# A graph layer on one core: written-out steps become loops on the engines, group joins move to the end of the edges

## The chip, the cores and the metric

The kernel runs on one core of a Trainium2 chip. The metric is the device time of one execution in microseconds (us). Three runs of the kernel before gave 1439.54, 1440.35 and 1447.51 us; the median is 1440.35.

## The reference, cut to what matters

There are N = 100000 nodes with 128 features, and E = 50000 edges sorted by `dst` (dst is 100000 times the square of a uniform number, so low nodes have more edges); `ED` is 64.

```python
deg = max(count of dst per node, 1)
edge_weight = (deg[src] * deg[dst]) ** -0.5
edge_msg = relu(edge_attr @ W1e + b1e) @ W2e + b2e
messages = (x[src] + edge_msg) * edge_weight[:, None]
agg = segment_sum(messages, dst, n)
combined = (1 + gin_eps) * x + agg
h = relu(combined @ W1n + b1n) @ W2n + b2n
out = h + x
out = out * rsqrt(mean(out * out) + 1.19e-07) * rms_w
result = layernorm(x + out)
```

## The kernel before, in words

**Edges.** The edges stand in 7 groups (G), each of 128 partitions with 56 edges in a row (GT = 56). One column of 128 edges, one per partition, is a tile t, from 0 to 391 (T = 392); four tiles are a batch, so there are 98 batches. Group r = 0 holds the edges with the highest dst, r = 6 those with the lowest. In the first stage (lines 909 to 934 and their like) the degrees are counted with one-hot matmuls; this stage alone runs as short loops on the engines (`run`, lines 373 to 381: 2 batches in a body, the wait values and columns worked out in registers).

Then come the edge batches, written out one by one. PE (`edge_step`, line 1266) turns the edge attributes, does the two matmuls of the edge MLP and looks up degrees by matmul (`pick_counts`). DVE (line 1053) picks the degrees (line 1018), forms the messages (line 1050) and adds up runs of equal dst along a partition (`sum_tile`, line 1041). ACT scales the messages (line 775) and the sums (line 789) and stores the sums to DRAM (`sums_scratch`, `store_sums`, line 747). The last tile of each group is not stored but kept in `tails`: a run of equal dst can go on in the next partition, so PE adds the tails of equal dst with a matmul (`join_tails`, line 1262), ACT scales them into `joined` (`join_scale`, line 755).

**POOL's list.** POOL issues indirect DMAs one by one. 392 gathers bring x[src] into `xs` (line 604; 40 batches of buffers, so gather of batch b waits for the message of batch b - 40). 385 scatters write the reloaded sums to `agg_scratch` (line 627), tile after tile; a tile with t % 56 = 55 has none. Blocks of 14 tiles are reloaded ahead by `refill` (line 608). From batch 46 on, 150 scatters (BESIDE) are spread between the gathers; the rest follows. `join(r)` (line 636) adds the joined tails of group r to `agg_scratch` and raises `fin_added` by 16. It is called in `scatter` at t = 56(r+1) + 6 for r = 0 to 5, and at the end for r = 6.

**Nodes.** The nodes go in 49 blocks of 2048 rows from the highest node down, four steps a block, 196 steps. SP loads x of a block (`load_x`, line 538; 3 buffers) and agg of a block (`load_sums`, line 542; 3 buffers):

```python
joins = sp.value_load(waits_i[0:1, i:i + 1], min_val=1, max_val=16 * G)
need(sp, cT_done, (i - AR + 1) * SPB)
sp.wait_ge(fin_added, joins)
sp.dma_start(ag[:, (i + 1) % AR, :, :], in_group_order(agg_d, i))...
```

`waits_i` is worked out on DVE (lines 1000 to 1009): for block i it is 16 times the number of groups whose last dst is at or above the block's first row. PE (line 1300) transposes x and agg into one bank (lines 1317 and 1321), multiplies with W1n and W2n (lines 1328 and 1308). DVE adds x (res, line 1137), ACT squares (line 837) and takes the root (line 813), DVE forms the product with rms_w (line 1156), z, the layer norm's statistics (line 1164), and the end result is z scaled and shifted (`finish`, line 1120, line 696, line 846). For the first 84 steps (ALONE = 21 blocks) DVE does z with four instructions (line 1190) and finishes three of four tiles itself; from then on POOL does the product x times rms (xsc, line 684) and the finishing (line 696), and DVE forms z with one instruction (line 1195).

The order on each engine is the order of these written-out steps; engines wait for each other through semaphores (`need` and `wait_ge`). All instructions of an engine run in order.

Of the kernel before, what the change touches and what calls it, by code (L numbers as in the profile page):

```python
# [5 lines left out]
class Count:  # L6


    def __init__(self, i, per, base, first=1):
        self.i, self.per, self.base, self.first = i, per, base, first  # L10

    def __add__(self, k):
        return Count(self.i, self.per, self.base + k, self.first)

    def __sub__(self, k):
        return Count(self.i, self.per, self.base - k, self.first)

    def __mul__(self, k):
        return Count(self.i, self.per * k, self.base * k, self.first)

    def value(self):
        return self.i * self.per + self.base if self.base >= 0 else self.i * self.per - -self.base


def build(nc, x, src, dst, edge_attr, W1n, b1n, W2n, b2n, W1e, b1e, W2e, b2e, gin_eps, rms_w, out):
# [3 lines left out]
    i32 = mybir.dt.int32  # L29
# [24 lines left out]
    XS = 40  # L54
# [8 lines left out]
    RB = 14  # L63
    RELOADS = T // RB
    PER_GROUP = GT // RB
# [17 lines left out]
    XR, AR = 3, 3  # L83
# [3 lines left out]
    ALONE = 21  # L87
    SPLIT = BLOCKS - 4
    SA = ALONE * SPB
# [5 lines left out]
    sums_d = nc.dram_tensor("sums_scratch", (RELOADS * P * RB, D), f32)  # L95

    with ExitStack() as ctx:
# [58 lines left out]
        tails = sb("tails", [P, G, D])  # L156
# [8 lines left out]
        src_x = sb("src_x", [P, T], i32)  # L165
        dst_x = sb("dst_x", [P, G, GT + 2], i32)
        dst_hi = sb("dst_hi", [P, T])
        dst_step = sb("dst_step", [P, T])
        src_lo = sb("src_lo", [P, T])
# [13 lines left out]
        dst_f = sb("dst_f", [P, G, GT + 2])  # L183
        gidx_i = sb("gidx_i", [P, G, GT], i32)
        length = sb("length", [P, T])
# [122 lines left out]
        xs_in = sems("xs_in", XS)  # L308
# [20 lines left out]
        scattered = sems("scattered", 2)  # L329
        fin_summed = sem("fin_summed")  # L330
# [27 lines left out]
        on_pool = sem("on_pool")  # L358
        on_act = sem("on_act")
        on_dve = sem("on_dve")  # L360
# [6 lines left out]
        def need(eng, s, value):  # L367
            if isinstance(value, Count):
                assert value.per * value.first + value.base > 0
# [31 lines left out]
        def plain(b):  # L401
            return TB - 1 if b % GB == GB - 1 else TB

        def spills(b):

            j = min(RB - b * TB % RB, plain(b))
            return [(0, j), (j, plain(b) - j)] if j < plain(b) else [(0, j)]

        def spilled(s, batches):
            return 16 * sum(len(spills(b)) for b in range(s, batches, SR))  # L410
# [4 lines left out]
        def late(B):  # L415
            return B >= BLOCKS - 2

        def scaled_steps(n, lag, near):
            if n < STEPS + 4:
                return [n - lag] if 0 <= n - lag < STEPS else []  # L420

            def reached(i):
                return min(STEPS + 4 - lag + 2 * (i - STEPS - 4), i - near)

            return list(range(reached(n), min(reached(n + 1), STEPS)))

        def pool_tiles(B):
            return () if B < ALONE or B == BLOCKS - 1 else (0, 1, 2) if B < SPLIT else (0, 1)

        def act_tiles(B):  # L430
            return (2, 3) if SPLIT <= B < BLOCKS - 2 or B == BLOCKS - 1 else (3,)

        def dve_tiles(B):
            return (0, 1, 2) if B < ALONE else (2,) if B == BLOCKS - 2 else (0, 1) if B == BLOCKS - 1 else ()

        def pool_steps(m):
            return sum(1 for i in range(m) if pool_tiles(i // SPB))

        def dve_steps(m):
            return sum(1 for i in range(m) if dve_tiles(i // SPB))  # L440

        def place(m):
            B = m // SPB
            return B, B % XR, (B + 1) % AR, m % SPB * TB

        def store_step(eng, k):
            B, o, c = BLOCKS - 1, (BLOCKS - 1) % OR, k * TB
            eng.wait_ge(on_dve, dve_steps(B * SPB + k + 1))
# [6 lines left out]
        def _(sp):  # L455
# [47 lines left out]
            def edge_loads(c):  # L503
# [8 lines left out]
                if r < G - 1:  # L512
                    rows(0, P, 0)
                else:
                    rows(PAD_P + 1, PAD_P + 113, 0)
                    rows(PAD_P + 113, P, 0)
                    skip = max(PAD_K - k, 0)
                    assert skip in (0, EB * TB)
                    if not skip:
                        rows(PAD_P, PAD_P + 1, 0)  # L520
# [29 lines left out]
            sp.wait_ge(msg_ready, XS + XS)  # L550
            for i in range(XR):
# [5 lines left out]
            for i in range(BLOCKS + OUT_LAG):  # L557
# [8 lines left out]
                elif C >= 0:  # L566
                    need(sp, on_pool, pool_steps((C + 1) * SPB))
                    sp.wait_ge(on_act, (C + 1) * SPB)
                    need(sp, on_dve, dve_steps((C + 1) * SPB))
# [6 lines left out]
        def _(pool):  # L576
# [14 lines left out]
            def gather(b):  # L591
# [8 lines left out]
                if b * TB == GT:  # L600
                    pool.wait_ge(src_rest, 16 * SRC_REST)
                for j in range(TB):
# [3 lines left out]
                                            ).then_inc(xs_in[b % XS], 16)  # L606

            def refill(q):
                for s in range(SR):
                    pool.wait_ge(stored[s], spilled(s, -(-(q + 1) * RB // TB)))  # L610
                need(pool, scattered[q % 2], 16 * sent(q))
                n = of_block(q)
                pool.dma_start(reload[:, q % 2, 0:n, :].rearrange("p t d -> p (t d)"),
                               bass.AP(sums_d, q * P * RB * D, [[RB * D, P], [1, n * D]])).then_inc(reloaded[q % 2], 16)

            def of_block(q):
                return RB - (q % PER_GROUP == PER_GROUP - 1)

            def sent(q):
                return sum(of_block(k) for k in range(q % 2, q, 2)) if q > 0 else 0  # L620

            def scatter(t):
# [10 lines left out]
                if t % GT == FIN_LAG and t > GT:  # L633
                    join(t // GT - 1)

            def join(r):
                for s in range(2):
                    pool.wait_ge(scattered[s], 16 * sent((r + 1) * PER_GROUP + s))
# [23 lines left out]
            BEFORE, BESIDE = 6, 150  # L662
# [10 lines left out]
            for t in range(BESIDE, T):  # L673
                scatter(t)
            join(G - 1)

            def node_step(n):
                m, s = n - 6, (n - 6) % 4
                if SA <= m < STEPS:
                    B, xsl, _, h = place(m)  # L680
                    pool.wait_ge(rms_ready, m + 1)
                    need(pool, z_ready, m - 1)
                    for j in range(TB):
                        last = pool.tensor_scalar(xsc[:, s % 2, j, :], xn[:, xsl, h + j, :], rms[:, s, j:j + 1], 1.0,  # L684
                                                  ALU.mult, ALU.mult)
                    last.then_inc(xsc_ready, 1)
                for m in scaled_steps(n, 18, 15):
                    v, B, o, h = m % ZR, m // SPB, m // SPB % OR, m % SPB * TB
                    tiles = pool_tiles(B)
                    if tiles:  # L690
                        if h == 0:
                            pool.wait_ge(mean_ready, B + 1)
                            pool.wait_ge(rstd_ready, B + 1)
                            need(pool, out_sent[o], B // OR * 16)
                        for j in tiles:
                            last = pool.tensor_scalar(on[:, o, h + j, :], z[:, v, j, :],  # L696
                                                      neg_mean[:, v // SPB, h + j:h + j + 1],
                                                      rstd[:, v // SPB, h + j:h + j + 1], ALU.add, ALU.mult)
                        last.then_inc(on_pool, 1)

            for n in range(SA, STEPS + 15):
                node_step(n)

        @block.scalar
        def _(act):
# [24 lines left out]
            def count_step(b, u):  # L730
                s = u % 2
                need(act, counted, b - 1)
                for j in range(TB):
                    act.activation(steps[:, s, j, :], iota_h[:, 0:P], ACT.Sign,
                                   bias=dst_step[:, bass.ds(at(b * TB + j), 1)]).then_inc(steps_ready, 1)

            run(act, BATCHES, 2, count_step)
# [4 lines left out]
            def take_inputs(b):  # L742
                act.wait_ge(eaT_done, b + 1)
                need(act, h_done, b - 1)
                act.activation(eaT[:, b % 2, :], ps[2][0:ED, :], ACT.Copy).then_inc(eaT_ready, 1)

            def store_sums(b):
# [608 lines left out]
```

## Time and profile before

| what | value |
|---|---|
| median of three runs | 1440.35 us |
| profiled execution: time / span | 1444.59 / 1442.8 us |
| instructions | 31691 |
| busy: PE | 1270.9 us (88%) |
| busy: DVE | 1314.2 us (91%) |
| busy: ACT | 1069.3 us (74%) |
| busy: POOL | 1114.7 us (77%) |
| mean granted TensorE clock | 0.952 |
| HBM | 232 GB/s over the span |

The span goes from the first to the last instruction; the time has about 1.8 us around it. A busy share is an average over stages; which engine is full changes from stage to stage. POOL's instructions are mostly DMA issues, some 1 us each with 0.3 us between them.

### The profile page before, as it was taken

Reading aid. Unit: us, or ns where it says so; the run is one execution under the profiler, and the core shown is the slowest. Engines: PE = TensorE matmul, PEld = TensorE weight load, DVE = VectorE, ACT = ScalarE, POOL = GpSimd, SP = SyncE. Lnnn points to the kernel's source line nnn. Section 1 sums busy time; section 2 is a strip of 40 time slices with the busy share of each in tenths; the row PEclk is TensorE's granted clock in tenths of the full one; section 3 lists DMA queues with packets and bytes.
Section 4 is the critical chain, followed back from the end, with each engine's and each line's share of the span. In section 5 each row is a group of like instructions: output and inputs, shape, how many; then the busy total and the mean of one; then the engine's idle time right before and its main releaser. Section 6 shows DMA issues by size and latency. Waiting matters only on the chain. (4 is left out here: it accounts for less than half of the span.)

```text
span 1442.8 us, 31691 instructions
## 1 busy us (share of the span) xinstructions
PE 1270.9 (88%) x7569; PEld 863.8 (60%) x7569; DVE 1314.2 (91%) x4495; ACT 1069.3 (74%) x3893; POOL 1114.7 (77%) x1593
## 2 busy tenths in 40 slices
PE   5999299999999999999978878788776899999993
PEld 2555156566565666656556666566554677777772
DVE  8999879989898989898949999999977999999998
ACT  5999136666666666666678777777765899999997
POOL 7777777677777777777777677776774799999897
PEclk9999689999999999999989999999997999999996
DMA  8999835545555455555657777777863777777764
GB/s 318 378 381 376 320 91 161 179 142 175 171 161 170 152 159 166 171 168 182 222 176 264 257 241 284 277 260 251 279 246 104 255 264 261 264 265 263 263 235 170
DMA packets 89004, 329.10 MB, mean 228 GB/s; under 512 B 22086, under 2 KB 29044, under 8 KB 63774
## 3 DMA queue, kind: packets, MB, share of 16 engines
q1 hardware_dynamic: 41516, 232.44, 44.9%
q0 software_dynamic: 29904, 69.02, 15.3%
q10 hardware_dynamic: 17426, 25.88, 5.2%
q8 instruction: 56, 0.92, 0.3%
q14 instruction: 102, 0.84, 0.2%
HBM read 181.41 MB, written 153.50 MB: 232 GB/s over the span
## 5 line engine op out<-in xcount | busy, mean ns | idle before, releaser
L627 POOL DMA_INDIRECT agg_scratch<-reload,sca_i x385 | 398.4, 1035 | 138.3 <-issue 127.9
L604 POOL DMA_INDIRECT xs<-in_x,src_x x392 | 389.1, 992 | 121.5 <-issue 114.6
L1249 PE MATMUL bank<-table,picks 128*128 128x391 f16 x1568 | 296.7, 331 | 0.0
L1018 DVE SCALAR_TENSOR_TENSOR picked<-iota_h,src_hi,bank 128x391 f16<-128x391 f16 x392 | 241.5, 617 | 33.7 <-PE bank L1249 32.8
L1308 PEld LDWEIGHTS bank<-w2n,hn 128*128 128x128 f32 x1568 | 211.8, 196 | 71.6 <-issue 65.5
L837 ACT ACTIVATE squares<-res 128x128 f32<-128x128 f32 x784 | 230.4, 298 | 25.0 <-DVE res L1137 24.9
L1328 PE MATMUL bank<-cT,w1n 128*128 128x512 f32 x392 | 212.4, 625 | 0.1
L1308 PE MATMUL bank<-w2n,hn 128*128 128x128 f32 x1568 | 211.6, 279 | 0.0
L1249 PEld LDWEIGHTS bank<-table,picks 128*128 128x128 f16 x1568 | 154.6, 99 | 86.3 <-issue 2.7
L766 ACT ACTIVATE he<-bank,b1e_c 128x512 f32<-128x512 f32 x98 | 67.3, 687 | 181.1 <-PE bank L1272 181.1
L684 POOL TENSOR_SCALAR xsc<-xn,rms 128x128 f32<-128x128 f32 x448 | 160.2, 386 | 52.3 <-DVE z L1195 49.0
L1317 PE MATMUL bank<-ident,xn 128*128 128x128 f32 x784 | 126.2, 286 | 75.5 <-DMA xn<-in_x 75.2
L1164 DVE BATCH_NORM_STATS2 stats<-z 128x6 f32<-128x128 f32 x784 | 169.8, 280 | 0.0
L1137 DVE TENSOR_TENSOR res<-bank,xn 128x512 f32<-128x512 f32 x196 | 134.7, 687 | 29.9 <-PE bank L1308 27.8
L824 ACT ACTIVATE hn<-bank,b1n_c 128x512 f32<-128x512 f32 x196 | 133.7, 682 | 23.8 <-PE bank L1328 23.4
L837 ACT ACTIVATION_READ_ACCUMULATOR squares<-res 128x1 f32 x784 | 149.2, 190 | 0.0
L1317 PEld LDWEIGHTS bank<-ident,xn 128*128 128x128 f32 x784 | 94.3, 146 | 84.4 <-DMA xn<-in_x 83.8
L696 POOL TENSOR_SCALAR on<-z,neg_mean,rstd 128x128 f32<-128x128 f32 x312 | 136.7, 448 | 0.3 <-issue 0.3
L1227 PE MATMUL bank<-oh_hi,steps 128*128 128x512 f16 x392 | 133.4, 383 | 1.1 <-DVE oh_hi L913 0.8
L1041 DVE SCALAR_TENSOR_TENSOR sums<-sums,cont,weights 128x128 f32<-128x128 f32 x378 | 132.4, 350 | 1.8 <-ACT scaled L789 1.1
L913 DVE TENSOR_SCALAR oh_hi<-iota_h,dst_hi 128x782 f16<-128x782 f16 x392 | 132.3, 419 | 1.3 <-PE bank L1228 1.3
L819 ACT ACTIVATE cT<-bank 128x512 f32<-128x512 f32 x196 | 113.9, 581 | 23.8 <-PE bank L1321 23.6
(168 smaller groups left out, 2452.2 us busy)
## 6 DMA issues: line engine op xcount, KB each, us to landing
xn<-in_x SPq DMA_DIRECT2D x49, 1024.0 KB, 6.3
ag<-agg_scratch SPq DMA_DIRECT2D x49, 1024.0 KB
agg_scratch<-zeros SPq DMA_DIRECT2D x48, 1024.0 KB
out<-on SPq DMA_DIRECT2D x48, 1024.0 KB, 7.9
sums_scratch<-scaled ACTq DMA_DIRECT2D x77, 256.0 KB, 2.3
reload<-sums_scratch POOLq DMA_DIRECT2D x21, 896.0 KB
lowq<-src_low_scratch SPq DMA_DIRECT2D x24, 512.0 KB, 4.6
ea<-in_edge_attr SPq DMA_DIRECT2D x42, 256.0 KB
```

The source lines that it names most:

```text
L604: pool.indirect_dma_start(out=xs[:, b % XS, j, :], out_offset=None, in_=x, in_offset=bass.IndirectOffsetOnAxis(ap=src_x[:, t:t + 1], axis= ...
L627: pool.indirect_dma_start(out=agg_rows, out_offset=bass.IndirectOffsetOnAxis(ap=sca_i[:, t:t + 1], axis=0), in_=reload[:, q % 2, c, :], in ...
L684: last = pool.tensor_scalar(xsc[:, s % 2, j, :], xn[:, xsl, h + j, :], rms[:, s, j:j + 1], 1.0, ALU.mult, ALU.mult)
L696: last = pool.tensor_scalar(on[:, o, h + j, :], z[:, v, j, :], neg_mean[:, v // SPB, h + j:h + j + 1], rstd[:, v // SPB, h + j:h + j + 1], ...
L837: last = act.activation(squares[:, s % 2, j, :], res[:, s, j, :], ACT.Square, accum_out=ssq[:, m // SPB % 4, s * TB + j:s * TB + j + 1])
L1018: return dve.scalar_tensor_tensor(picked[:, j, :], iota_h[:, 0:PICK], src_hi[:, b * TB + j:b * TB + j + 1], ps[COUNTS[j]][:, 0:PICK], ALU. ...
L1137: dve.tensor_tensor(res[:, s, :, :].rearrange("p j d -> p (j d)"), ps[4 + s % 2][:, :], xn[:, xsl, h:h + TB, :].rearrange("p j d -> p (j d)"),
L1164: last = dve.bn_stats(stats[:, (v // SPB) % 2, (v % SPB) * TB + j, :], z[:, v, j, :])
L1249: last = pe.matmul(ps[COUNTS[tile]][:, 0:PICK], picks[:, b % 2, c, tile * P:(tile + 1) * P], table[:, c, d, :], start=c == 0 and d == 0, s ...
L1308: last = pe.matmul(ps[4 + s][:, j * P:(j + 1) * P], hn[:, s, j * P:(j + 1) * P], w2n[:, :], start=False, stop=j == TB - 1)
L1317: pe.matmul(ps[s][:, j * P:(j + 1) * P], xn[:, xsl, h + j, :], ident[:, :], is_transpose=True, start=j == 0, stop=False)
L1328: pe.matmul(ps[2 + s][:, :], w1n[:, :], cT[:, s, :], start=True, stop=True).then_inc(hn_done, 1)
```

## The change

It touches four things.

1. **Loops.** Edge and node steps run as loops on PE, ACT, DVE and POOL (`eng.Fori`), with the first and last steps still written out. A body has 8 edge batches or 16 node steps (ROUND). In a body, step numbers are `Count` values: each wait value and each column of a table is worked out in a register. Rounds: edges 11 each on PE, ACT and DVE; nodes 11 on PE, 10 on ACT, 3 and then 7 on DVE, 7 on POOL. The counting loops stay, with their first batches written out.
2. **Tails and joins.** All tiles of a group, the last too, are summed and stored alike, a batch with one DMA; reload blocks are 16 tiles. SP reads the tails of groups 0 to 5 back from DRAM with one DMA, after the batches of those groups are stored; PE joins them after its last edge matmul, ACT scales them in its last edge steps. POOL's joins 0 to 3 stand after scatters 300 to 303, joins 4 and 5 after 310 and 366, join 6 at the end as before. The 150 early scatters begin at batch 50 in place of 46.
3. **Handover.** POOL begins xsc with node step n = 82 (product m = 75) and finishing with m = 64 in that same step; DVE finishes up to there.
4. **Buffers.** x and agg of a block have 4 buffers in place of 3; SP waits for the zeroed agg and for the stored sums before it loads x. Gathers use 8 semaphores in place of 40, each gather waiting for the landing of the one 8 batches before.

```diff
-    RB = 14
-    RELOADS = T // RB
-    PER_GROUP = GT // RB
+    RB = 4 * TB
+    RELOADS = -(-T // RB)
+    EARLY = 4
...
-    XR, AR = 3, 3
+    XR, AR = 4, 4
...
-    ALONE = 21
     SPLIT = BLOCKS - 4
-    SA = ALONE * SPB
+    LONE, ROUND = 34, SPB * XR
+    BOTH = LONE + 3 * ROUND
+    SA, SF = BOTH - 7, BOTH - 18
...
-        def run(eng, total, unroll, step, peel=0):
-            rounds = total // unroll - peel
-            for n in range(unroll):
-                step(n, n % unroll)
-            with eng.Fori(1, rounds) as i:
-                for u in range(unroll):
+        def run(eng, first, rounds, unroll, step):
+            with eng.Fori(0, rounds) as i:
+                for u in range(first, first + unroll):
                     step(Count(i, unroll, u), u)
-            for n in range(rounds * unroll, total):
-                step(n, n % unroll)
+            return first + rounds * unroll
+        def apart(eng, passed):
+            eng.sem_inc(passed, 1)
+        def live(n, total):
+            return not isinstance(n, int) or 0 <= n < total
+        def column(a, t):
+            return a[:, bass.ds(at(t), 1)]
...
+            for s in range(SR):
+                sp.wait_ge(stored[s], stores(s, (G - 1) * GB))
+            sp.dma_start(tails[:, :, :], bass.AP(sums_d, ((GB - 1) * P * TB + TB - 1) * D,
+                                                 [[TB * D, P], [GB * P * TB * D, G - 1], [1, D]])).then_inc(tails_in, 16)
...
-                joins = sp.value_load(waits_i[0:1, i:i + 1], min_val=1, max_val=16 * G)
+                joins = sp.value_load(waits_i[0:1, i:i + 1], min_val=16, max_val=16 * G)
                 need(sp, cT_done, (i - AR + 1) * SPB)
                 sp.wait_ge(fin_added, joins)
...
+                need(pool, xs_in[b % XF], b // XF * 16 * TB)
...
-                if t % GT == FIN_LAG and t > GT:
-                    join(t // GT - 1)
...
-            BEFORE, BESIDE = 6, 150
+            BEFORE, BESIDE, EARLY_AT = 10, 150, 300
...
             for t in range(BESIDE, T):
                 scatter(t)
+                for r in range(G - 1):
+                    if t == (EARLY_AT + r if r < EARLY else (r + 1) * GT + 30):
+                        join(r)
             join(G - 1)
...
-            for n in range(SA, STEPS + 15):
-                node_step(n)
+            node_step(BOTH - 1, BOTH - 1)
+            pool.wait_ge(mean_ready, SF // SPB + 1)
+            pool.wait_ge(rstd_ready, SF // SPB + 1)
+            pool.wait_ge(on_main, SF)
+            for n in range(run(pool, BOTH, 7, ROUND, node_step), STEPS + 15):
+                node_step(n, n)
...
-            for b in range(BATCHES + 6):
-                edge_step(b)
-            join_scale(G - 1)
+            for b in range(9):
+                edge_step(b, b)
+            for b in range(run(act, 9, 11, 8, edge_step), BATCHES + 6):
+                edge_step(b, b)
+                if b == BATCHES:
+                    act.wait_ge(fin_summed, EARLY)
+                    for r in range(EARLY):
+                        join_scale(r, ps[2], r)
...
-                return dve.scalar_tensor_tensor(picked[:, j, :], iota_h[:, 0:PICK],
-                                                src_hi[:, b * TB + j:b * TB + j + 1], ps[COUNTS[j]][:, 0:PICK],
-                                                ALU.is_equal, ALU.mult, accum_out=deg[:, b % DR, j:j + 1])
+                return dve.scalar_tensor_tensor(picked[:, j, :], iota_h[:, 0:PICK], column(src_hi, b * TB + j),
+                                                ps[COUNTS[j]][:, 0:PICK], ALU.is_equal, ALU.mult,
+                                                accum_out=deg[:, u % DR, j:j + 1])
...
+            for b in range(10):
+                edge_step(b, b, (b - 2) % XS)
+            with dve.Fori(0, 11) as i:
+                slot = nc.s_assert_within((i + 1) * XF - ((i + 1) * 13 >> 6) * XS, 0, XS - XF,
...
+                for u in range(10, 10 + XF):
+                    edge_step(Count(i, XF, u), u, slot + (u - 10))
+            for b in range(10 + 11 * XF, BATCHES + 4):
+                edge_step(b, b, (b - 2) % XS)
...
-            for n in range(STEPS + 16):
-                node_step(n)
+            for n in range(LONE):
+                node_step(n, n)
+            run(dve, LONE, (BOTH - LONE) // ROUND, ROUND, node_step)
+            for n in range(run(dve, BOTH, 7, ROUND, node_step), STEPS + 16):
+                node_step(n, n)
...
-            for b in range(BATCHES + 1):
-                edge_step(b)
-            join_tails(G - 1)
+            for b in range(8):
+                edge_step(b, b)
+            for b in range(run(pe, 8, 11, 8, edge_step), BATCHES + 1):
+                edge_step(b, b)
+                if b == BATCHES - 1:
+                    pe.wait_ge(tails_in, 16)
+                    for r in range(EARLY):
+                        join_tails(r, ps[2], r, tails[:, r, :])
...
-            for n in range(STEPS + 4):
-                node_step(n)
+            for n in range(8):
+                node_step(n, n)
+            for n in range(run(pe, 8, 11, ROUND, node_step), STEPS + 4):
+                node_step(n, n)
```

## Rows read from the trace of the kernel before

**Rows 1.** The span in 40 equal slices, busy share of each in tenths.

```profile
POOL 7777777677777777777777677776774799999897
```

**Rows 2.** Busy by stage: stretch, its length, each engine's busy us (instructions), PEclk, DMA, GB/s.

```profile
198.00:731.00 533.00, 517.11 (x2972) 316.07 (x2970) 472.35 (x1637) 349.57 (x1066) 405.24 (x413) 0.99 0.54 168
731.00:1091.00 360.00, 288.77 (x1740) 220.14 (x1739) 331.34 (x1248) 262.14 (x1072) 267.06 (x269) 0.92 0.71 250
1091.00:1443.00 352.00, 308.66 (x1986) 240.00 (x1986) 330.26 (x1083) 322.02 (x1345) 291.40 (x750) 0.95 0.67 239
```

**Rows 3.** Scatters of line 627 by stretch: POOL's busy us (instructions), PEclk, DMA, GB/s.

```profile
0.00:728.70 728.70, 150.35 (x148) 0.97 0.63 212
728.70:949.80 221.10, 153.93 (x147) 0.93 0.72 252
```

**Rows 4.** Instructions of line 641, the joins: durations ns, first and last start us.

```profile
L641 POOL DMA_INDIRECT agg_scratch<-joined,fin_i x7: 1586/1592/1610, 453.3 to 1085.8; - x7
```

**Rows 5.** DVE's products of line 1156 by stretch, columns as in rows 3.

```profile
748.40:1036.50 288.10, 50.60 (x75) 0.93 0.73 257
1036.50:1130.70 94.20, 14.40 (x21) 0.87 0.55 193
1130.70:1428.00 297.30, 67.56 (x99) 0.98 0.70 249
```

**Rows 6.** Who waited for whom, whole span: us in total, times, longest us.

```profile
DVE z L1195 <- POOL xsc L684: 14.0, 1, 14.0
...
POOL agg_scratch L627 <- DMA reload<-sums_scratch: 8.8, 3, 4.4
...
POOL xs L604 <- DVE msg L1050: 2.1, 7, 0.3
```

**Rows 7.** The chain that ended last, in order: start us, us, what.

```profile
1143.38 0.89 PE bank L1308 x8
...
1146.22 0.89 PE bank L1308 x8
...
1312.11 6.00 DMA xn<-in_x
```

**Rows 8.** Timeline at the end of the edges: start us, us, engine, line, operation.

```profile
725.80 0.69 DVE L1050 TENSOR_TENSOR msg<-bank,xs 128x512 f32<-128x512 f32 x1 [4.10 <-DMA xs<-in_x,src_x]
...
731.86 0.87 PEld L1321 LDWEIGHTS bank<-ident,ag 128*128 128x128 f32 x4
```

**Rows 9.** Timeline of POOL's scatters, three places.

```profile
260.90 1.08 POOL L627 DMA_INDIRECT agg_scratch<-reload,sca_i  x1 [6.14 <-issue]
...
728.75 0.98 POOL L627 DMA_INDIRECT agg_scratch<-reload,sca_i  x1 [0.30 <-issue]
...
949.84 0.98 POOL L627 DMA_INDIRECT agg_scratch<-reload,sca_i  x1 [0.31 <-issue]
```

**Rows 10.** DMA queues and issues (KB each, median us to landing).

```profile
q8 instruction: 56, 0.92, 0.3%
...
xn<-in_x SPq DMA_DIRECT2D x49, 1024.0 KB, 6.3
...
sums_scratch<-scaled ACTq DMA_DIRECT2D x77, 256.0 KB, 2.3
...
xs<-in_x,src_x POOLq DMA_INDIRECT x392, 3.5
```

**Rows 11.** Counting loops, lines 377 and 913: durations ns min/median/max, starts us; last row idle us.

```profile
L377 DVEq COMPARE_BRANCH  x48: 50/56/72, 22.1 to 148.5; - x48
...
L377 PEldq COMPARE_BRANCH  x47: 76/208/231, 22.9 to 146.8; - x47
...
L377 DVEq ALU_OP  x48: 40/40/52, 22.0 to 148.4; - x48
...
L913 DVEq FUSED_REGOPS  x384: 57/57/65, 19.0 to 148.2; - x192
...
  PE bank L1228: 1.3, 2
```

More of the change, by code:

```diff
@@ L399, in runs_of, with stores, scatters @@
             return bass.AP(edges.tensor, at_edge, [[GT, rows], [1, n]])
[L401 to L410, printed above, removed]
+        def stores(s, batches):
+            return 16 * len(range(s, batches, SR))
+        def scatters(q):
+            return sum(t % GT < GT - 1 for k in range(q % 2, q, 2) for t in range(k * RB, min((k + 1) * RB, T)))
         def in_group_order(a, i):
@@ L514, in edge_loads @@
                 else:
[L515 to L520, printed above, removed]
+                    assert PAD_K == EB * TB
+                    rows(PAD_P + (k == 0), P, 0)
             sp.wait_ge(low_out, 16)
@@ L550, in _ @@
             sp.wait_ge(msg_ready, XS + XS)
+            for k in range(ZERO_AHEAD):
+                sp.wait_ge(agg_zeroed[k], 16 * len(range(k, ZERO_DMAS, ZERO_AHEAD)))
             for i in range(XR):
@@ L605, in gather @@
                                             in_offset=bass.IndirectOffsetOnAxis(ap=src_x[:, t:t + 1], axis=0)
-                                            ).then_inc(xs_in[b % XS], 16)
+                                            ).then_inc(xs_in[b % XF], 16)
             def refill(q):
+                batches = min((q + 1) * RB, T) // TB
                 for s in range(SR):
[L610 to L620, printed above, removed]
+                    pool.wait_ge(stored[s], stores(s, batches))
+                need(pool, scattered[q % 2], 16 * scatters(q))
+                n = batches - q * RB // TB
+                pool.dma_start(reload[:, q % 2, 0:n * TB, :].rearrange("p (b j) d -> p b (j d)", j=TB),
+                               bass.AP(sums_d, q * P * RB * D, [[TB * D, P], [P * TB * D, n], [1, TB * D]])
+                               ).then_inc(reloaded[q % 2], 16)
             def scatter(t):
@@ L683, in node_step @@
                     for j in range(TB):
-                        last = pool.tensor_scalar(xsc[:, s % 2, j, :], xn[:, xsl, h + j, :], rms[:, s, j:j + 1], 1.0,
+                        last = pool.tensor_scalar(xsc[:, w % 2, j, :], xn[:, xsl, h + j, :], rms[:, w % 4, j:j + 1], 1.0,
                                                   ALU.mult, ALU.mult)
                     last.then_inc(xsc_ready, 1)
[L687 to L699, printed above, removed]
@@ L834, in node_step @@
+                k, c = (n - 14) // SPB, (u - 14) // SPB
+                if u % SPB == 2 and late(k) and k < BLOCKS:
+                    root_variance(k, c)
+                m, w = n - 5, u - 5
+                if live(m, STEPS):
+                    s = w % 4
+                    act.wait_ge(res_ready, at(m + 1))
                     if s == 0:
@@ L849, in node_step @@
                     last.then_inc(on_act, 1)
-            for n in range(STEPS + 16):
-                node_step(n)
+            for n in range(36):
+                node_step(n, n)
+            for n in range(run(act, 36, 10, ROUND, node_step), STEPS + 16):
+                node_step(n, n)
             for k in range(SPB // 2, SPB):
@@ L942, in _ @@
             pick_column(0, 1).then_inc(picks_ready, 1)
+            dve.memset(groups(cont[:, :])[:, :, 0], 0.0)
+            dve.memset(sums[:, 1, TB - 1, :], 0.0)
             dve.wait_ge(cnt_parted, 1)
@@ L1043, in sum_tile @@
[L1043 to L1054 removed]
+                need(dve, summed, b * TB + j)
@@ L1113, in set_variance, with chain @@
                                          ALU.mult, ALU.add).then_inc(variance_ready, 1)
-            def chain(n, lag, phase, of_late, operation):
+            def chain(n, u, lag, phase, of_late, operation):
                 k = (n - lag) // SPB
-                if n % SPB == phase and 0 <= k < BLOCKS and late(k) == of_late:
-                    operation(k)
-            def finish(m):
-                v, B, o, h = m % ZR, m // SPB, m // SPB % OR, m % SPB * TB
-                dve.wait_ge(rstd_ready, B + 1)
-                dve.wait_ge(mean_ready, B + 1)
-                need(dve, out_sent[o], B // OR * 16)
-                for j in dve_tiles(B):
+                if u % SPB == phase and live(k, BLOCKS) and late(k) == of_late:
+                    operation(k, (u - lag) // SPB)
@@ L1130, in node_step @@
-            def node_step(n):
-                m, s = n - 4, (n - 4) % RR
-                if 0 <= m < STEPS:
-                    _, xsl, _, h = place(m)
-                    dve.wait_ge(o_done, m + 1)
+                last.then_inc(finished, 1)
+            def node_step(n, u):
+                both = u >= BOTH
+                m, s = n - 4, (u - 4) % RR
+                if live(m, STEPS):
+                    _, xsl, _, h = place(m, u - 4)
+                    dve.wait_ge(o_done, at(m + 1))
@@ new lines, in node_step @@
+                chain(n, u, 14, 2, False, sum_parts)
+                chain(n, u, 15, 3, False, set_variance)
+                k, c = (n - 17) // SPB, (u - 17) // SPB
+                if u % SPB == 1 and live(k, BLOCKS) and not late(k):
+                    invert_spread(k, c)
+                    if isinstance(k, int) and k == BLOCKS - 3:
+                        set_offset(k, c)
+                k, c = (n - 18) // SPB, (u - 18) // SPB
+                if u % SPB == 2 and live(k, BLOCKS) and not late(k) and not (isinstance(k, int) and k == BLOCKS - 3):
+                    set_offset(k, c)
@@ new lines, in node_step @@
+                chain(n, u, 12, 0, True, part_means)
+                chain(n, u, 14, 2, True, invert_spread)
+                m, w = n - 7, u - 7
+                v, s = w % ZR, w % 4
+                if live(m, STEPS):
+                    _, xsl, _, h = place(m, w)
+                    dve.wait_ge(q_ready, at(m + 1))
+                    need(dve, on_act, m - ZR + 1)
+                    if both:
+                        need(dve, on_main, m - ZR + 1)
+                        dve.wait_ge(xsc_ready, at(m - SA + 1))
+                        dve.tensor_tensor(z[:, v, :, :].rearrange("p j d -> p (j d)"), ps[7][:, :],
+                                          xsc[:, w % 2, :, :].rearrange("p j d -> p (j d)"), ALU.add).then_inc(z_ready, 1)
+                    else:
+                        dve.wait_ge(rms_ready, at(m + 1))
@@ L1197, in node_step @@
-                chain(n, 12, 0, True, sum_parts)
-                m = n - 18
-                if 0 <= m < SA:
-                    finish(m)
-                m = n - 16
-                if (BLOCKS - 2) * SPB <= m < STEPS:
-                    finish(m)
-            for n in range(STEPS + 16):
-                node_step(n)
+                chain(n, u, 12, 0, True, sum_parts)
+                if live(n - 18, STEPS) and not both:
+                    finish(n - 18, u - 18, (0, 1, 2), on_main)
+                m = n - 16
@@ L1230, in count_step @@
                 last.then_inc(counted, 1)
-            run(pe, BATCHES, 2, count_step, peel=1)
+            for b in range(2):
+                count_step(b, b)
+            for b in range(run(pe, 2, BATCHES // 2 - 2, 2, count_step), BATCHES):
+                count_step(b, b)
             pe.wait_ge(step_set, 6)
```

534 lines of the change are left out of this document (263 added, 271 removed).

## Prediction

> **What bounds the kernel now.** I read the slices first [rows 1], then busy times by stage [rows 2]. Four stages show. Until 198 us the degrees are counted. From 198 to 731 the edge batches run and PE is the bound (517.1 busy of 533, against DVE's 472.4). From 731 to 1091 DVE does the node steps almost alone while POOL still sends scatters. From 1091 POOL shares the node steps.
>
> POOL has hardly an idle slice until the joins are out, the last at 1085.8 [rows 1, 4]. It issues 392 gathers and 385 scatters, one every 1.3 us, and reaches scatter 150 only as the edges end: 148 scatters have started by 728.7 us and 295 by 949.8 [rows 3]. So POOL is a long chain of its own, and only its small outputs are needed early: join 0 was issued at 453.3 us [rows 4].
>
> The node steps are counted by the DVE product of line 1156 [rows 5]: 75 of them take 748.4 to 1036.5 us, 3.84 us each. The 21 around the handover take 94.2 us, 4.49 each, with 14.0 us of DVE waiting for POOL's first xsc [rows 6]. The last 99 take 297.3 us, 3.00 each. In that last stage the chain of waits comes back to the same link once per block: z of an old block frees the xn buffer, the load takes 6.0 us, PE goes on [rows 7]. The sums in agg are there in time: the first ag transposes start at 731.86, 6 us after the last message of the edges [rows 8].
>
> **The change, part by part.** The sum is made against the profiled execution, span 1442.8 us, time 1444.59.
>
> *The joins (the large term).* Before, POOL issued join r during the scatters at t = 56(r+1)+6. After, joins 0 to 3 stand at t = 300 to 303. What waits for join 0 is not the end but the start of the node stage: load_sums(0) on SP waits for fin_added of at least 16, which join 0 alone gives; the block has at least one group, since its first row, 97952, is below the last edge's dst. Behind that wait on SP lie load_sums(1), every later xn and ag load and every store. PE's first node step transposes xn and then waits for that ag, in order, so ACT and DVE have nothing either.
>
> When does POOL get to t = 300? It sends no scatter where t % 56 = 55, so this is its 296th. In the trace of before that is the one at 949.84, and join 0 would stand one issue later, at 951.1 [rows 9]. After, POOL gets there a little sooner. Up to t = 150 (728.75 before) it loses two joins of about 2 us (1.59 each [rows 4] and the issue) and the 6.1 us before its first scatter [rows 9], since refill(0) now comes four batches later: about 717. From 150 to 300 the trace took 221 us. Of this are three joins and stalls of up to 4.4 us for a reload that shared the DMA queues with node blocks [rows 6, 9]; those blocks now wait. Undisturbed, one scatter takes 1.29 (0.98 and 0.30 issue): 147 x 1.29 = 190, and nine refills of about 0.9 us make 198. So join 0 is issued at 717 + 198 = 915. It executes (1.6) and lands (a gather: 3.5, in the issue table), then 1 MB of ag lands (xn: 6.3) [rows 4, 10]: about 927 against 731.86. **Start of the node steps: +195 us.** Bounds: +187 if the refills hide (8 us), +230 if it keeps the 951.1 of before (951.1 + 11.4 - 731.9).
>
> What hid the joins was the position, two to six groups ahead of need. Joins 1 to 6 cost nothing: group 1 is first needed at block 12 (dst of edge 42831, about 73,400 by the square law), some 190 us after the new start, and POOL ends its list before.
>
> *The end of the edges.* Tails now go through DRAM and are joined by PE after the last batch, ACT scales behind it, SP waits for the stored sums before it loads xn. All of it takes a few DMA trips of 2.3 to 6.3 us [rows 10] near 731 us, in a stretch that now waits until 927: no cost. The cover gone, it would be some 10 us.
>
> *Edge loops.* DVE gets 9 register columns and at most some 16 register waits per batch. A column's register operation took 57 ns on DVE in the counting loop, an addition 40 [rows 11]. If nothing hid them that is 9 x 0.057 + 16 x 0.04 = 1.15 us on 4.82 (472.4 / 98); from below 0, as the counting loop shows: 384 of them, and DVE idle only 1.3 us in 392 instructions of that line [rows 11]. Whichever: the edges may last until about 915, (915 - 198) / 98 = 7.3 us a batch against 5.44 now. Cost: none, except that gathers of batches 40 to 49 follow the edges closely (2.1 us of waiting now [rows 6]); slower edges move POOL by up to 10 us, inside the +230.
>
> *POOL joins earlier.* DVE is alone for 75 products in place of 84, and POOL's finishing starts in the same step as its xsc, so DVE has no leftovers. POOL has been idle since about 1050 when step 82 comes, so DVE doesn't wait. The 21 products around the handover take 21 x 3.00 = 63.1 in place of 94.2: **-31 us**. The first 75 stay at 3.84: DVE is full there, and POOL's idleness doesn't help it.
>
> *XR, AR 4 in place of 3.* This cuts the link of 6 us per block in the last stage [rows 7]. What is late next is PE, whose undisturbed step is 2.84 us (1143.38 to 1146.22 [rows 7]). The 121 joint steps gain between 0 and 0.16 each, 0 to 19 us; DVE and ACT are over 90% busy too [rows 2], so I take the middle: **-9 us**.
>
> *Node loops.* Per step DVE has about 13 waits, so some 10 additions of 40 ns: unhidden 0.4 x 196 = 78 us, fully hidden 0; the nearest row is the counting loop, nearly all hidden, and I take 0.05 a step, 10 us. The loops go back to their start 8 times on DVE, 10 on PE, 9 on ACT. Rows give 0.06 us (DVE) and 0.21 (PE) for bodies of a few tens of instructions [rows 11]. These bodies are some hundreds. From above I take one code packet (queue 8: 0.3% of 16 engines' 1442.8 us over 56 packets, 1.2 us each) and a landing of 2.3 [rows 10]: 3.5 us. The middle for DVE, 8 x 1.8, is 15 us. **+25 us** together, bounds 0 to 106.
>
> A rule speaks against the loops here. The Trainium skill (Runtime: NRT & Kernel Launch, Instruction fetch mechanics) says that a taken branch to code outside the two blocks held stalls until the block is fetched. The branches of before are too short to show it; if it holds on DVE, ACT and PE alike, it is the second rival.
>
> *Sum.* 1442.8 + 195 - 31 - 9 + 25 = 1622.8 span; with the 1.8 us around it 1624.6. The profiled execution stands 4.2 above the median of the runs (1440.35): **1620 us**.
>
> **The rivals.**
>
> 1. *The edges become later than POOL's t = 300.* POOL then waits in join 0 with 91 scatters behind it. For: 9 columns and 16 waits, and back edges every 8 batches. Against: it needs over 7.3 us a batch, and my unhidden bound is 4.82 + 1.15 + 3.5 / 8 = 6.4. At 8 us a batch the edges end near 982 + 10, 65 later than the 927 less ag's 6: about 1690.
>
> 2. *Back edges reload code on each of three engines,* at different steps, and the two-deep buffers pass each stall on: 27 x 3.5 = 95 in place of 15: 1700. For: PE, DVE and ACT are all over 85% busy in the last stage [rows 2], no one can make up for another. Against: the stalls may fall together.
>
> 3. *The node start is not held (not slower).* The place is load_sums(0): if its ag were loaded near 731 as before, +195 falls away and the rest stands: 1425, or 1400 with free loops. It decides at a start less than some 20 us late, so join 0 by about 740. For: POOL is only at scatter 150 then and the list could run ahead if gathers were cheaper. Against: 784 issues at 1.25 to 1.29 us each, with nothing in the change that shortens one. Even if every node step then ran at PE's 2.84, 927 + 196 x 2.84 is 1484: no gain in the steps makes up for the start.
>
> **How the numbers follow.** Forecast 0.76 with a range of its own from 1577 (+187, -19 and free loops) to 1665; edges late 0.08, code reloads 0.12, start not held 0.04. The range to 1715 takes in both slow rivals. A difference under 0.5% (7 us) can't be told from none here. Faster 0.03, same 0.02, slower 0.95.
>
> **What would show it.** Right: PE, DVE and ACT idle from about 735 to 925 with POOL alone busy; the first join near 915; PE's first ag transposes waiting for the ag load; from there 75 steps of 3.8 to 4 us and 121 of about 3. POOL idle between its last join, near 1050, and step 82, near 1230. The code reload shows as gaps of 1 us or more every 16 steps on one engine. Wrong: ag transposes before 800 us, or edge batches over 7.3 us.

## The result and the profile after

The changed kernel takes 1594.76 us (median of 10 runs, 1593.86 to 1595.34) against 1440.3 for the kernel before, ratio 1.1065, 95% interval 1.1035 to 1.1096: slower by 154 us. Its profiled execution has a span of 1594.1 us, 151.3 longer than before. The forecast was 1620.

The 40 slices of the changed kernel, busy tenths (a slice is 39.9 us):

```profile
PE   6998499999999999990000059888788999999993
...
DVE  8999889999999999991000029999999999999998
...
POOL 7777777777777777777777757760000899999997
PEclk9999699999999999995555579999999999999997
```

PE and DVE stand still in slices 19 to 23, from about 730 us, while POOL goes on as before; then POOL rests in slices 28 to 31 (its row answers to [rows 1]). TensorE's granted clock stands at the lower of its levels, 1.2 of 2.4 GHz, while PE has nothing to do. Three of the longest waits of the whole span (us in total, times, longest):

```profile
DVE res L1173 <- PE bank L1352: 220.9, 5, 214.2
...
PEld bank L1365 <- DMA ag<-agg_scratch: 205.4, 1, 205.4
...
POOL xsc L700 <- DVE z L1231: 157.2, 1, 157.2
```

Before, the ag transposes waited for nothing [rows 8]. Now PE's first one waits 205.4 us for the load of ag, DVE's first res behind it (220.9 in five waits, nearly all in one), and POOL later waits 157.2 us for step 82. The timeline where that wait ends shows what released it (start, us, engine, line, operation):

```profile
923.22 0.98 POOL L637 DMA_INDIRECT agg_scratch<-reload,sca_i  x1 [0.30 <-issue]
924.50 1.62 POOL L652 DMA_INDIRECT agg_scratch<-joined,fin_i  x1 [0.30 <-issue]
...
928.33 14.18 SPq L557 DMA_DIRECT2D ag<-agg_scratch  x5
...
933.28 0.72 PEld L1365 LDWEIGHTS bank<-ident,ag 128*128 128x128 f32 x4 [205.38 <-DMA ag<-agg_scratch]
```

The scatter at 923.22 is the 296th, t = 300; join 0 follows, 3.8 us behind its start SP issues the ag loads, and PE starts 5.0 us after that. Scatters by stretch, as in [rows 3], and DVE's products by stretch, as in [rows 5]:

```profile
0.00:725.70 725.70, 149.63 (x148) 0.97 0.62 211
725.70:923.20 197.50, 144.60 (x147) 0.50 0.29 93
```

```profile
951.00:1241.20 290.20, 50.65 (x75) 0.96 0.56 205
1241.20:1300.00 58.80, 14.29 (x21) 1.00 0.70 268
1300.00:1580.00 280.00, 67.49 (x99) 0.99 0.68 259
```

POOL needs 197.5 us from t = 150 to 300, with 0.29 of the DMA engines busy, in place of 221.1 us at 0.72. The products take 3.87, 2.80 and 2.83 us each in the three stretches, in place of 3.84, 4.49 and 3.00.

### The profile page after: what moved, and what is told of

The parts are those of the page before. It is cut to its first block, busy times and chain, and to the rows that moved or that the text cites. A ratio compares the mean times of both kernels' runs of the same rounds, so it can differ in the third digit from the quotient of the medians.

```text
span 1594.1 us, 34782 instructions
## 1 busy us (share of the span) xinstructions
PE 1261.2 (79%) x7569; PEld 853.3 (54%) x7569; DVE 1304.1 (82%) x4413; ACT 1066.2 (67%) x3900; POOL 1142.1 (72%) x1686
## 4 chain that ended last, share of the span: by engine, by line
POOL 29%; DVE 23%; PE 22%; issue 17%; DMA 5%; DVEq 1%; POOLq 1%; ACT 0%; ACTq 0%
POOL xs L618 15%; POOL agg_scratch L637 14%; PE bank L1352 7%; PE bank L1374 7%; DVE z L1231 5%; DVE oh_hi L937 5%; DMA reload<-sums_scratch 4%; PE bank L1365 3%; PE bank L1361 3%; DVE on L1162 3%; DVE xsc L1193 3%; DVE stats L1200 3%; DVE res L1173 2%; PE bank L1348 2%; DMA agg_scratch<-reload,sca_i 1%
## 5 line engine op out<-in xcount | busy, mean ns | idle before, releaser
L637 POOL DMA_INDIRECT agg_scratch<-reload,sca_i x385 | 386.9, 1005 | 124.4 <-issue 110.3
L1173 DVE TENSOR_TENSOR res<-bank,xn 128x512 f32<-128x512 f32 x196 | 134.0, 683 | 224.3 <-PE bank L1352 220.9
L700 POOL TENSOR_SCALAR xsc<-xn,rms 128x128 f32<-128x128 f32 x484 | 171.6, 372 | 176.5 <-DVE z L1231 157.2
L1365 PE MATMUL bank<-ident,ag 128*128 128x128 f32 x784 | 119.9, 276 | 205.0 <-DMA ag<-agg_scratch 205.0
L841 ACT ACTIVATE cT<-bank 128x512 f32<-128x512 f32 x196 | 132.6, 677 | 208.4 <-PE bank L1365 208.4
L860 ACT ACTIVATE squares<-res 128x128 f32<-128x128 f32 x784 | 250.8, 401 | 29.2 <-DVE res L1173 29.2
L1365 PEld LDWEIGHTS bank<-ident,ag 128*128 128x128 f32 x784 | 94.1, 143 | 205.4 <-DMA ag<-agg_scratch 205.4
L860 ACT ACTIVATION_READ_ACCUMULATOR squares<-res 128x1 f32 x784 | 201.9, 294 | 0.0
L713 POOL TENSOR_SCALAR on<-z,neg_mean,rstd 128x128 f32<-128x128 f32 x372 | 161.3, 443 | 0.0
L846 ACT ACTIVATE hn<-bank,b1n_c 128x512 f32<-128x512 f32 x196 | 151.5, 773 | 3.6 <-PE bank L1374 3.6
L1064 DVE SCALAR_TENSOR_TENSOR sums<-sums,cont,weights 128x128 f32<-128x128 f32 x392 | 137.7, 351 | 14.6 <-issue 6.1
```

The lines of the kernel that those rows point to most:

```text
L637: pool.indirect_dma_start(out=agg_rows, out_offset=bass.IndirectOffsetOnAxis(ap=sca_i[:, t:t + 1], axis=0), in_=reload[:, q % 2, c, :], in ...
L700: last = pool.tensor_scalar(xsc[:, w % 2, j, :], xn[:, xsl, h + j, :], rms[:, w % 4, j:j + 1], 1.0, ALU.mult, ALU.mult)
L860: last = act.activation(squares[:, s % 2, j, :], res[:, s, j, :], ACT.Square, accum_out=ssq[:, w // SPB % 4, s * TB + j:s * TB + j + 1])
L1173: dve.tensor_tensor(res[:, s, :, :].rearrange("p j d -> p (j d)"), ps[4 + s % 2][:, :], xn[:, xsl, h:h + TB, :].rearrange("p j d -> p (j d)"),
L1365: last = pe.matmul(ps[s][:, j * P:(j + 1) * P], ag[:, asl, h + j, :], ident[:, :], is_transpose=True, start=False, stop=j == TB - 1)
```

## The experiments

**1. Early joins.** The changed kernel with its first four joins put where the scaled tails are ready:

```diff
-                    if t == (EARLY_AT + r if r < EARLY else (r + 1) * GT + 30):
+                    if t == ((150, 151, 176, 232)[r] if r < EARLY else (r + 1) * GT + 30):
```

> The changed kernel with joins 0 to 3 at scatters 150, 151, 176 and 232 in place of 300 to 303, all else alike. Theory (the start of the node steps is held by join 0): the first ag transposes come at about 736 us, near 197 earlier; the product of step 75 comes at about 1044, but POOL ends its list only at 1077 to 1090, so DVE waits for it some 30 to 45 us; time 1420 to 1440, below the kernel before. Rival (the loops themselves cost the time, the wait for ag only stands in for it): over 1550.

Measured: 1436.91 us (1435.45 to 1437.75), 0.9965 of the kernel before (0.9936 to 0.9994): 0.35% apart, well under 2%. Join 0 and PE's first ag transposes in the timeline:

```profile
725.66 1.05 POOL L637 DMA_INDIRECT agg_scratch<-reload,sca_i  x1 [0.30 <-issue]
727.02 1.61 POOL L652 DMA_INDIRECT agg_scratch<-joined,fin_i  x1 [0.30 <-issue]
```

```profile
735.44 1.12 PE L1365 MATMUL bank<-ident,ag 128*128 128x128 f32 x4 [6.72 <-DMA ag<-agg_scratch]
```

What DVE then waits for at the handover (us in total, times, longest):

```profile
DVE z L1226 <- POOL xsc L700: 34.8, 1, 34.8
```

The place of four joins moves the time by 158 us. All loops, the tails through DRAM and the register work are still in it. The theory's 1420 to 1440 holds, the rival's 1550 does not.

**2. Late joins alone, in the kernel before.**

```diff
-                if t % GT == FIN_LAG and t > GT:
-                    join(t // GT - 1)
+                for r in range(G - 1):
+                    if t == (300 + r if r < 4 else (r + 1) * GT + 30):
+                        join(r)
```

> The kernel before, written-out steps and all, with its joins 0 to 3 at scatters 300 to 303, join 4 at 310, join 5 at 366. Theory (held start): the node steps begin near 930 to 960 us and the time is 1615 to 1650, above the changed kernel by what its earlier handover and its buffers give (20 to 55). Rival (loops or the way of the tails cost it): under 1480.

Measured: 1633.08 us (1627.62 to 1634.85), ratio 1.1335 (1.1267 to 1.1403). Its wait for ag, and its 21 products at the handover (columns as in [rows 5]):

```profile
PEld bank L1322 <- DMA ag<-agg_scratch: 202.9, 1, 202.9
```

```profile
1238.70:1317.60 78.90, 15.22 (x21) 0.94 0.58 201
```

Written-out steps with late joins wait for ag as the loops do, 202.9 us. The position of the joins is enough for the loss and, by the first run, needed for it. The other parts of the change together are then worth 1633.1 - 1594.8 = 38 us of gain.

**3. Three buffers again.** The changed kernel, loads paced as with three buffers (and only three xn blocks loaded ahead):

```diff
-                need(sp, z_ready, (i - XR + 1) * SPB)
+                need(sp, z_ready, (i - 3 + 1) * SPB)
...
-                need(sp, cT_done, (i - AR + 1) * SPB)
+                need(sp, cT_done, (i - 3 + 1) * SPB)
```

> The changed kernel, but xn and ag of a block are loaded only when the block three earlier is done with, as with three buffers. Theory (the fourth buffer took the 6 us load out of the chain of the shared steps): the shared steps go back from 2.82 to about 3.0 us, time 1610 to 1620. Rival (the loops made the shared steps shorter): within 5 us of 1595.

Measured: 1625.3 us (1622.67 to 1625.45). The last 99 products:

```profile
1307.00:1609.60 302.60, 67.64 (x99) 0.99 0.68 243
```

They take 3.06 us each, against 2.83. The direction is the theory's; the loss, 30.5 us, is over the 15 to 25 that were expected. It doesn't lie in these 99 alone (22.6 us): the 21 products before them take 66.7 us, from 1240.39 to 1307.10, against 58.9. Why the last 99 take some 4.6 us more than in the kernel before (298.0), which had three buffers too, isn't shown.

**4. Only xn paced as with three buffers** (the first of the two lines above, and three xn blocks loaded ahead).

> The changed kernel with only the xn loads paced as with three buffers; ag keeps four. Theory (the link in the chain is z to xn load to PE): all of the loss of the run with both, 1620 to 1626. Rival (agg's load, behind the same SP queue, is the link): within 5 us of 1595.

Measured: 1626.98 us (1626.68 to 1628.03). Its last 99 products, and three links of its chain of waits (start, us, what):

```profile
1308.60:1610.90 302.30, 67.57 (x99) 0.99 0.68 243
```

```profile
1406.19 6.31 DMA xn<-in_x
1412.55 0.66 PE bank L1361 x4
...
1418.60 6.46 DMA xn<-in_x
```

The loss is all there with xn alone, 1 us over the top of what was expected. The chain is again z, load, PE, once per block of 12.4 us, as in [rows 7]. With four xn buffers it is gone: the chain of the changed kernel from 1400 to 1450 us holds instructions of PE alone. Its busy times from 1310 to 1570 us (PE, PEld, DVE, ACT, POOL) show PE, DVE and ACT full, each over 258 of 260 us:

```profile
1310.00:1570.00 260.00, 258.94 (x1727) 204.16 (x1726) 258.10 (x848) 260.00 (x1122) 247.43 (x642) 1.00 0.69 263
```

**5. Node steps written out.** The changed kernel with the node loops on PE, ACT, DVE and POOL turned into written-out steps:

```diff
+        def written(eng, first, rounds, unroll, step):
+            for n in range(first, first + rounds * unroll):
+                step(n, n)
+            return first + rounds * unroll
...
-            for n in range(run(pe, 8, 11, ROUND, node_step), STEPS + 4):
+            for n in range(written(pe, 8, 11, ROUND, node_step), STEPS + 4):
```

> The changed kernel with its node steps written out again on PE, ACT, DVE and POOL; edge and counting loops stay. Theory (register work and back edges are hidden): within 5 us of 1595. Rival (25 us of the forecast were put on them; code reloads would make it 95): 10 to 95 us faster.

Measured: 1593.38 us (1592.63 to 1594.88), 1.4 us under the changed kernel, whose runs go from 1593.86 to 1595.34, so the two overlap. With the joins late, the node loops cost next to nothing; run 6 shows where some of the 1.4 us can lie.

**6. Bodies of 32 node steps.**

```diff
-            for n in range(run(dve, BOTH, 7, ROUND, node_step), STEPS + 16):
+            for n in range(run(dve, BOTH, 3, 2 * ROUND, node_step), STEPS + 16):
...
-            for n in range(run(act, 36, 10, ROUND, node_step), STEPS + 16):
+            for n in range(run(act, 36, 5, 2 * ROUND, node_step), STEPS + 16):
...
-            for n in range(run(pe, 8, 11, ROUND, node_step), STEPS + 4):
+            for n in range(run(pe, 8, 5, 2 * ROUND, node_step), STEPS + 4):
```

> The changed kernel with bodies of 32 node steps in place of 16: DVE's shared loop (3 rounds, about 525 instructions), ACT's loop (5 rounds, about 560) and PE's (5 rounds, about 715). The bodies of the changed kernel, 260 to 360 instructions, went back without a gap. Theory (code is fetched ahead and a back edge is free whatever its length): within 4 us of 1595, and no gap behind the branches. Rival (a body of over 512 instructions has to be fetched again at each of the 2 back edges on DVE and 4 on ACT): gaps of 1 to 3.5 us there, 3 to 15 us slower.

Measured: 1599.73 us (1599.41 to 1601.22), 5.0 us slower. In the changed kernel the branches take what they took in the counting loop [rows 11] (duration ns min/median/max):

```profile
L385 ACTq COMPARE_BRANCH  x69: 40/45/54, 21.9 to 1560.4; - x69
...
L385 PEldq COMPARE_BRANCH  x69: 76/208/231, 23.3 to 1526.9; - x69
...
L385 DVEq COMPARE_BRANCH  x58: 50/56/72, 22.4 to 1556.4; - x58
```

With the long bodies DVE stops behind each of its two back edges (branches at 1328.07 and 1422.22 us): it works off what is queued, z the last, and then stands, with nothing that the profile shows releasing it:

```profile
1328.86 0.62 DVE L1226 TENSOR_TENSOR z<-bank,xsc 128x512 f32<-128x512 f32 x1
1333.68 0.69 DVE L1173 TENSOR_TENSOR res<-bank,xn 128x512 f32<-128x512 f32 x1 [4.20 <-issue]
```

```profile
1427.98 0.69 DVE L1173 TENSOR_TENSOR res<-bank,xn 128x512 f32<-128x512 f32 x1 [4.35 <-issue]
```

The changed kernel has this gap too, only shorter, behind both back edges of DVE's first node loop (branches at 1109.3 and 1173.8 us; gaps of 0.70 and 0.71). With the joins early (run 1) the same loop stands for 2.40 and 2.43 us, in run 8 once for 3.31. The first gap of the changed kernel and of run 1:

```profile
1112.32 0.69 DVE L1173 TENSOR_TENSOR res<-bank,xn 128x512 f32<-128x512 f32 x1 [0.70 <-issue]
```

```profile
916.35 0.69 DVE L1173 TENSOR_TENSOR res<-bank,xn 128x512 f32<-128x512 f32 x1 [2.40 <-issue]
```

Counted in the trace from branch to branch, a body of this first loop has some 330 instructions, one of DVE's shared loop 263, and with 32 steps 503. Behind the back edges at 263 DVE has no gap. So both the theory and the expectation's "without a gap" fell: the back edge is free at 263 and costs DVE 0.7 to 3.3 us at 330 and 4.2 and 4.35 us at 503. The rival's gaps came, for DVE alone and below the 512 instructions that it named; ACT's and PE's long bodies (some 557 and 710 instructions) show no gap behind their shared-stage branches that the short ones don't show too.

That DVE waits for its code is argued, not shown. Code packets of the changed kernel, and of this one:

```profile
q14 instruction: 51, 0.42, 0.1%
q8 instruction: 11, 0.18, 0.0%
```

```profile
q14 instruction: 93, 0.76, 0.2%
q8 instruction: 16, 0.26, 0.1%
```

These are 47 more, but the number alone tells nothing: the written-out steps of run 5 fetched 115 packets and show no such gap. What speaks for code is the place: between the branch and the end of each of the gaps above one packet of queue 14 moves, and from 1284.2 to 1290 us, behind a branch of the 263, none.

**7. Handover at step 66,** joins late as they are:

```diff
-    BOTH = LONE + 3 * ROUND
+    BOTH = LONE + 2 * ROUND
...
-            for n in range(run(pool, BOTH, 7, ROUND, node_step), STEPS + 15):
+            for n in range(run(pool, BOTH, 8, ROUND, node_step), STEPS + 15):
```

DVE's shared loop gets 8 rounds in place of 7 as well.

> The changed kernel, joins late as they are, with POOL taking over at step 66 in place of 82. POOL is free from 1079 us and step 66 comes near 1186. Theory (a lone step costs 4.0, a shared one 2.83, and nothing else hangs on the handover): 16 x 1.19 = 19 us faster, 1574 to 1578. Rival (the shared steps are bound by something that the lone ones prepare, so steps are only shifted): within 5 us of 1595.

Measured: 1575.54 us (1575.35 to 1576.42), 19.2 us faster, as the theory has it. Its last 120 products, 2.83 us each:

```profile
1220.00:1559.40 339.40, 81.68 (x120) 0.99 0.69 262
```

**8. Early joins and handover at step 90.** From the first run:

```diff
-    LONE, ROUND = 34, SPB * XR
+    LONE, ROUND = 42, SPB * XR
...
-            for n in range(run(dve, BOTH, 7, ROUND, node_step), STEPS + 16):
+            for n in range(run(dve, BOTH, 6, ROUND, node_step), STEPS + 16):
```

POOL's shared loop gets 6 rounds as well.

> Early joins as in the first of these runs, and POOL takes over at step 90 in place of 82 (the lone loop starts at 42, six shared rounds). In the first run DVE waited 34.8 us for POOL at the handover. Theory: 8 more lone steps of 4.09 fill that wait, the product of step 83 comes at about 1080, just as POOL is free, and 112 shared steps of 2.83 and 14 us follow: 1410 to 1418. Rival (the shared steps are slower when POOL has not rested, or the wait comes back in another form): 1425 to 1440.

Measured: 1415.08 us (1411.5 to 1423.03), ratio 0.9851 (0.9814 to 0.9888): 11% below the changed kernel and 1.5% below the kernel before, a small difference but one whose interval lies clear of 1. The median is in the theory's 1410 to 1418; two of the six runs lie above it (1420.28 and 1423.03). The slices of its profiled execution (span 1409.8):

```profile
PE   5999389999999999999949888878788999999992
...
DVE  8999979999999999999947999999999999999998
...
POOL 7777777677777777777776777777778999999997
```

The hole is gone on PE and DVE, and POOL has no rest: the step where it takes over fits the end of its list again.

## Why the prediction was right, and where its sizes were off

The mechanism was right: load_sums(0) waits for join 0, and behind it SP, PE, ACT and DVE. Runs 1 and 2 show it from both sides. The sum was 28.7 us too large against the span: the start came 6.4 us later than forecast, the other three terms together 35.1 lower. Its terms, from the products and the first ag transposes of both traces:

| term | forecast | measured |
|---|---|---|
| start of the node steps | +195 | 933.28 - 731.86 = +201.4 |
| loops: start to first product, 75 lone steps | +25 | (17.2 - 15.4) + (290.8 - 289.2) = +3.4 |
| 21 products at the handover | -31 | 58.9 - 94.3 = -35.4 |
| buffers, on the last 99 products | -9 | 279.9 - 298.0 = -18.1 |
| all | +180 | +151.3 |

*Join 0.* Forecast at 915, measured at 924.5. From t = 150 to 300 the 198 us that were worked out came as 197.5 (with ten refills of 0.83, where nine of 0.9 were put). The part that failed is the one before: POOL was to be at t = 150 at 717 (728.75 less two joins of 2 and 6.1 is rather 718.7) and was there at 725.7, 3 us before its old time. "The 6.1 us before its first scatter" did not go. In POOL's waits up to 726 us it stands as 6.3 us for the reload:

```profile
POOL agg_scratch L637 <- DMA reload<-sums_scratch: 6.6, 2, 6.3
```

refill(0) is issued right ahead of scatter 0, so scatter 0 waits for the landing wherever the pair stands in the list. Moving it by four batches moved the wait with it. The landing after the join was 8.8 us in place of 11.4.

*The end of the edges.* Forecast: no cost under the wait. It was hidden; with the wait gone (run 1) the first ag transposes come at 735.44, 3.6 us later than before, where some 10 were put.

*Edge loops.* The last message comes at 721.83 (725.80 before), batches take 5.40 us in place of 5.46 between the 10th and the 90th message. Up to 7.3 would have been hidden. The first rival needed that and did not come. (Its price had a slip: 982 + 10 is 71 later than 927 less 6, not 65.)

*Node loops.* The 25 us were the largest miss: register operations and back edges were to be partly seen, and 3.4 us were. Of these 1.8 lie before the first product and 1.4 are the two gaps of 0.70 and 0.71 behind DVE's back edges (run 6); the 75 steps without the gaps take 289.4 us, against 289.2 in the kernel before. So DVE's register work was hidden, and the middle of 1.8 us for a back edge, which had no row at this length, was too much for six of DVE's eight and more than the other two cost here. The second rival had gaps on three engines; they came on DVE alone, and small. The rule of the Trainium skill that stood behind it (Runtime: NRT & Kernel Launch, Instruction fetch mechanics: a taken branch to code outside the two blocks held waits for its fetch) can be read in DVE's rows: no gap at 263 instructions, 0.70 at 330, 4.2 at 503. Which blocks a body touches no trace shows, and ACT's rows, no gap at some 557, don't bear it out.

*Buffers.* The load went out of the chain, and PE's undisturbed 2.84 us [rows 7], named as the upper end, is what came: 2.83. DVE and ACT, over 90% busy before, could go along until they too were full (run 4), so half was the wrong choice. Undone, the fourth xn buffer costs 30 to 32 us (runs 3 and 4), more than the forecast's ceiling of 19.

*Handover.* The -31 took steps of 3.00; at 2.80 it is -35.4. That the two are so close is partly chance, as three things share the 35.4. By the late start alone the 94.3 us fall to 78.9 (run 2, with the old handover): POOL is through with its list, and DVE's 14.0 us of waiting for it [rows 6] go. With the earlier handover and three buffers they are 66.7 (run 3), and the fourth buffer gives the last 7.8. (Runs 2 and 3 differ in more than this, so the shares are near values.) So handover and late start together gave 27.6 of the 31, and the buffers 7.8 + 18.1 = 25.9 where 9 were put. POOL's last join stood at 1077.2 instead of near 1050, still long before the first shared product at 1241.2. Run 7 gives the price of a lone step against a shared one by itself: 19.2 / 16 = 1.2 us.

## What to carry to other kernels

When a change moves a small transfer in the list of an engine that issues in order, look for whoever waits for it at the start of the next stage, and count the list's issues up to the new place: 147 scatters of 1.3 us, 197.5 us with their refills, make up nearly all of the 201.4 us by which the node steps started late. A parameter such as the handover step was fitted to a start; when the start moves by 200 us it no longer fits, and in either direction it can be read from the last issue of the list and the price of a step. A 6 us load that comes back once per block in the chain of waits is worth one more buffer, even where engines are over 90% busy.

## What was not expected of the hardware

A loop's back edge was free on DVE at 263 instructions a body and left DVE idle at 330 (0.70 and 0.71 us in the changed kernel, 2.40 and 2.43 in run 1) and at 503 (4.20 and 4.35); ACT's and PE's longer bodies paid nothing that can be seen. Where between 263 and 330 it begins was not tried, and why the same loop stands longer while POOL still scatters is not shown; the DMA engines are then busier (0.74 of the time over products 24 to 72 in run 1, 0.54 in the changed kernel).

These gaps are also the whole price of the loops in DVE's lone steps. Over products 24 to 72 such a step takes 4.09 us in run 1, 4.02 in the changed kernel and 3.98 written out, in the kernel before and in run 5 alike. The two gaps, 4.83 and 1.41 us, are 0.10 and 0.03 a step: without them both loops are at 3.99.
